# Four sum banks with two transpose banks, and another order of VectorE's work, in the attention loop of a two-layer graph kernel

**Profiler page.** One profiled execution on the slowest core, in us unless ns is written; L12 is line 12 of the kernel. 1 busy time (PEld: TensorE's weight loads), 2 busy tenths in 40 slices (PEclk: granted clock), 3 DMA queues, 4 the chain that ended last, 5 costly groups with the idle time before them and its releaser, 6 DMA issues.

```text
span 1904.0 us, 33664 instructions
## 1 busy us (share of the span) xinstructions
PE 1648.3 (87%) x7493; PEld 1070.7 (56%) x7493; DVE 1505.1 (79%) x5076; ACT 941.5 (49%) x2711; POOL 1330.8 (70%) x1356
## 2 busy tenths in 40 slices
PE   6999999689989999897878877878788888888886
PEld 3456556456656556554544555544466567766664
DVE  8999977567578877648988888888478888888887
ACT  2422576245545545444655656656145455544443
POOL 0077777677777777756777777777577777777773
PEclk9999999699989999998999999999678877778787
DMA  6322211456646555553333333333211111111110
GB/s 202 133 90 90 90 46 51 134 137 166 167 141 165 152 157 153 156 145 104 105 107 104 106 106 106 107 104 104 77 31 34 34 34 37 33 34 37 34 34 23
DMA packets 101881, 184.23 MB, mean 97 GB/s; under 512 B 33058, under 2 KB 44812, under 8 KB 101692
## 3 DMA queue, kind: packets, MB, share of 16 engines
q0 software_dynamic: 55680, 116.29, 24.2%
q1 hardware_dynamic: 46012, 65.80, 9.8%
HBM read 125.19 MB, written 56.79 MB: 96 GB/s over the span
## 4 chain that ended last, share of the span: by engine, by line
PE 22%; POOL 14%; issue 8%; DVE 7%; DMA 5%; DVEq 2%; ACT 0%; ACTq 0%; POOLq 0%
POOL arena L470 14%; PE bank L725 9%; DMA arena<-y_rows,dst_idx 5%; PE bank L618 3%; PE bank L733 3%; DVE acc L1221 2%; PE turn L725 2%; DVE zbuf L1363 1%; DVEq L334 1%; PE bank L503 1%; PE turn L606 1%; DVE arena L1392 1%; DVE zbuf L1369 0%; PE turn L520 0%; PE turn L522 0%
## 5 line engine op out<-in xcount | busy, mean ns | idle before, releaser
L470 POOL DMA_INDIRECT arena<-y_rows,dst_idx x782 | 761.1, 973 | 269.1 <-issue 211.1
L618 PE MATMUL bank<-arena,hot 128*128 x1664 | 483.2, 414 | 131.3 <-DMA arena<-y_rows,dst_idx 86.0
L470 POOL DMA_INDIRECT arena<-attention_rows,src_idx x391 | 383.1, 980 | 131.8 <-issue 108.8
L618 PEld LDWEIGHTS bank<-arena,hot 128*128 128x128 f32 x1664 | 296.4, 197 | 312.8 <-issue 285.6
L1221 DVE TENSOR_TENSOR acc<-bank,acc 128x256 f32 (+1 forms) x749 | 317.1, 423 | 138.0 <-PE bank L618 71.9
L503 PE MATMUL bank<-arena,hT 128*128 128x512 f32 x700 | 334.4, 609 | 0.1
L725 PE MATMUL bank<-arena,hot 128*128 128x260 f32 x666 | 257.7, 504 | 52.2 <-DVE acc L1221 51.7
L448 POOL DMA_INDIRECT slots<-arena x176 | 184.7, 1049 | 146.5 <-DVE arena L1079 90.5
L1221 DVE TENSOR_TENSOR xb<-bank,xb 128x256 f32 x416 | 173.3, 417 | 59.6 <-PE bank L618 55.2
L750 ACT ACTIVATE arena<-arena,src_hi 128x128 f16<-128x128 f16 x392 | 145.4, 562 | 134.2 <-DVE arena L1089 134.2
L725 PEld LDWEIGHTS bank<-arena,hot 128*128 128x128 f32 x666 | 141.1, 241 | 124.2 <-issue 96.8
(11 more groups left out here) (240 smaller groups left out, 2307.6 us busy)
## 6 DMA issues: line engine op xcount, KB each, us to landing
y_rows<-arena SPq DMA_DIRECT2D x200, 256.0 KB
arena<-y_rows,dst_idx POOLq DMA_INDIRECT x782, 2.8
arena<-attention_rows,src_idx POOLq DMA_INDIRECT x391, 2.4
arena<-in_L_gnn_W SPq DMA_DIRECT2D x16, 256.0 KB, 4.7
out<-arena SPq DMA_DIRECT2D x24, 128.0 KB, 1.7
slots<-arena POOLq DMA_INDIRECT x176
xb<-in_x SPq DMA_DIRECT2D x1, 1280.0 KB, 6.2
xb<-in_x SPq DMA_DIRECT2D x1, 1152.0 KB
```

The lines of the kernel that those rows point to most:

```text
L470: pool.indirect_dma_start(out=ring[:, c % RING, :], out_offset=None, in_=table, in_offset=bass.IndirectOffsetOnAxis(ap=o.idx[:, c:c + 1], ...
L618: last = pe.matmul(sum_ps[p % 3][:, v * D:(v + 1) * D], hot[:, ring_slot(g, 2 * h + v), :], ring_rows[layer][:, bass.ds(places[2 * h + v], ...
```

**Timings so far.**

| what | value |
|---|---|
| time, median of 3 runs | 1903.48 us (1902.33 to 1906.06) |
| profiled execution, its own time | 1906.06 us |
| its span in the trace | 1904.0 us |
| PE busy (TensorE matmul) | 1648.3 us, 87% |
| DVE busy (VectorE) | 1505.1 us, 79% |
| ACT busy (ScalarE) | 941.5 us, 49% |
| POOL busy (GpSimd) | 1330.8 us, 70% |
| additions of the attention sums and of layer 1's, L1221 into acc | 749 instructions, 317.1 us |
| sums of the attention layer, L725 into bank | 666 matmul records, 257.7 us |
| gathers of attention rows, L470 | 391, 383.1 us |

**Computes.**

```python
def _L1_gnn_ref(h, W, Wl, Wr, b, edge_index):
    x = h @ W
    el = x @ Wl.T
    er = x @ Wr.T
    src, dst = (edge_index[0], edge_index[1])
    e = el[src] + er[dst]
    e = jnp.exp(jax.nn.leaky_relu(e, negative_slope=0.2))
    rowsum = jax.ops.segment_sum(e, src, num_segments=N)
    w = e / jnp.maximum(rowsum, EPS)[src]
    heads = [jax.ops.segment_sum(w[:, hd:hd + 1] * x[dst], src, num_segments=N) for hd in range(H)]
    out = jnp.stack(heads, axis=1)
    out = jax.nn.elu(out + b)
    return out.reshape(N, H * x.shape[1])
```

**Patch.** In the attention loop the sums go to four banks, one for each chunk of a group, instead of five in rotation. The bank freed by this becomes a second transpose bank, used in turn. VectorE's work of a step is put in another order: the one-hot comes first, ahead of the loads of the tile numbers, and each weighing goes ahead of the addition of the same place instead of behind the next.

```diff
@@ -137,8 +137,6 @@
         perm_ps = [t[:, :].bitcast(F32) for t in turn16]
         sum_ps = bank[0:3]
         look_ps = bank[4]
-
-        sum3_ps = bank[0:4] + [perm_ps[1]]
         y_ps = (bank[3], bank[5], perm_ps[1])
...
@@ -720,9 +718,9 @@
                             pe.wait_ge(rhs_done, 3 * g + u + 1)
                         else:
                             pe.wait_ge(rhs_act, g + 1)
-                        at_least(pe, added3, 4 * g + u - 4)
+                        at_least(pe, added3, 4 * (g - 1) + u + 1)
                         r = ring_slot(g, u)
-                        pe.matmul(sum3_ps[(4 * g + u) % 5][:, 0:AW], hot[:, r, :], arhs[:, r, :],
+                        pe.matmul(bank[u][:, 0:AW], hot[:, r, :], arhs[:, r, :],
                                   start=True, stop=True).then_inc(summed3, 1)
...
@@ -735,7 +733,7 @@
                 if s < GROUPS:
-                    turn_hot(s, turn16[0], hot3, (hotT3, s), turnT3)
+                    turn_hot(s, turn16[s % 2], hot3, (hotT3, s - 1), turnT3)
...
@@ -865,7 +863,7 @@
                 if s < GROUPS:
                     act.wait_ge(turnT3, s + 1)
                     at_least(act, looked3, s - 1)
-                    act.activation(hotT[:, s % 2, :], turn16[0][:, 0:512], ACT.Copy).then_inc(hotT3, 1)
+                    act.activation(hotT[:, s % 2, :], turn16[s % 2][:, 0:512], ACT.Copy).then_inc(hotT3, 1)
...
@@ -1404,19 +1402,18 @@
             for s in range(T3[LAST] + 2):
-
+                if s < GROUPS:
+                    at_least(dve, hot3_w, s - 3)
+                    hot_group(s).then_inc(hot3, 1)
                 g = s - 5
                 if 0 <= g < GROUPS:
                     ids = tile_ids(DVE, by_src, g)
-                for u in range(5):
-                    if u < 4 and 0 <= g < GROUPS:
+                for u in range(4):
+                    if u < 3 and 0 <= s - 3 < GROUPS:
+                        weigh(s - 3, u, places)
+                    if 0 <= g < GROUPS:
                         dve.wait_ge(summed3, 4 * g + u + 1)
-                        add_sum(4 * g + u, ids[u], sum3_ps[(4 * g + u) % 5][:, 0:AW], added3, acc, AW)
-                    if u == 0 and s < GROUPS:
-                        at_least(dve, hot3_w, s - 3)
-                        hot_group(s).then_inc(hot3, 1)
-                    if 1 <= u <= 3 and 0 <= s - 3 < GROUPS:
-                        weigh(s - 3, u - 1, places)
+                        add_sum(4 * g + u, ids[u], bank[u][:, 0:AW], added3, acc, AW)
```

**Effect.** The edit cost 0.93% of the run time.

The changed kernel takes 1920.17 us (1919.11 to 1922.24, 4 runs) against 1903.81 us (1902.33 to 1906.06, 4 runs) before: 16.4 us more, ratio 1.0093 with a 95% interval of 1.0076 to 1.0109. Forecast was plus 9 us. The profiled execution of the changed kernel took 1918.7 us, with a span of 1916.8 us.

The account below looks back on a forecast made before the run. VectorE was taken to bound the attention loop: 4 us for its order, 6 for normalisations and 3 for extra waits, less some 4 of waiting for sums, gave plus 9 us. Forecast 1912 us, 1900 to 1930; faster 0.13, same 0.22, slower 0.65.

Parts of the forecast that it names:

- VectorE sets the pace of the attention loop: Attention loop, 1395 us to the end: VectorE lost only 9.4 us to TensorE's sums; TensorE waited 51.7 us for VectorE's additions.
- the 9.4 us that VectorE was said to lose to TensorE's sums: Attention loop before the change: VectorE's waiting for TensorE's sums, of which some 4 us was expected to go.
- The second transpose bank frees nothing, and four sum banks cost little: Attention loop, TensorE: look-up already waits for ScalarE's copy before the next transposes; four banks add one addition's wait, 3 us allowed.
- plus 3 us for extra waits: Attention loop: allowance for TensorE waiting for one more addition and its last sum of a group following the last addition.
- minus 4 us of waiting: Attention loop: some 4 us of VectorE's 9.4 us of waiting for sums saved, as additions come later in the group.
- The one-hot over the register loads is worth at most 0.25 us: Head of each group on VectorE: the one-hot's 0.42 us covers 0.41 us of loads, gaining at most about 0.25 us.
- strongest case for a gain: Attention loop, VectorE: loads hide completely, 0.41 us a group; gathers limit the gain to 5.7 us, about 1898 us; faster 0.13.
- Neighbouring additions lose 0.29 us: Last two additions of a group on VectorE: the second waits for the first, 0.64 us start to start against 0.35.
- The net of an ordinary step, 0.04 us: VectorE's order in each attention group: loss at the last two additions less the one-hot's gain; 4 us lost over 104 groups.
- The normalisation straight behind an addition, 0.24 us at each of 25 tiles: Tile ends on VectorE: normalisation starts 0.59 us after an addition, against 0.35 us behind independent work; 6 us lost.
- The gathers as a floor about 5.7 us below the kernel before: End of the attention loop: last gather's row lands in about 2.4 us, so VectorE gains at most 5.7 us, about 1898 us.

**Why the forecast had the right sign and half the size.**

The forecast was 1912 us, about 9 us more than before; the kernel took 16.4 us more. The main cause of the 16.4 us is the new order of VectorE's work in the attention loop. With the new order alone, on the old banks, the kernel took 1925.1 us (ratio 1.0113); with the new banks alone, in the old order, 1905.2 us (ratio 1.0004), beside 1904.7 us for the kernel before.

Within the order, two losses outweigh one gain in an ordinary step. A step has eight large operations on VectorE of 0.42 us each: a one-hot, four additions and three weighings. The last two additions became neighbours, and each addition waits for the one before: 0.63 us from start to start instead of 0.34. The scores now come straight behind an addition, and their register load comes only after that addition's wait: 0.81 us from the last large operation to the scores instead of 0.58. Against that the one-hot is hidden under the loads of the tile numbers, which gives back 0.37 us (0.59 + 0.35 us from the last operation on the scores to the second large one became 0.09 + 0.48). Net 0.29 + 0.23 - 0.37 = 0.15 us by these medians; the whole step's median rose by 0.19 us and its mean by 0.16 us. Each loss was taken out by itself. With additions and weighings alternating, the 0.63 us fell to 0.33 and the kernel took 1909.5 us; with only the load moved ahead of the last addition, the 0.81 us fell to 0.42 and it took 1901.5 us. In both, VectorE then waited for gathered rows (21.3 and 17.4 us), so what each loss is worth by itself is read from the distances and not from the kernels' times. No run took out both.

Point by point:

- **VectorE sets the pace of the attention loop: right.** Its order alone moved the time. TensorE's waits for additions went from 51.7 us (first four banks) and 12.2 us (fifth) to 72.5 us, and the sum looked at in the changed kernel was ready 3 us before its addition. But the 9.4 us that VectorE was said to lose to TensorE's sums were hardly that: 20 of these 21 waits, and 4 more for the fifth bank, stood behind the register loads at the head of a step, with the 0.41 us that the gap has there in any case.
- **The second transpose bank frees nothing, and four sum banks cost little: right.** The banks alone measured no difference. The forecast had allowed plus 3 us for extra waits and minus 4 us of waiting, as additions come later. Neither showed: the 4 us were to come out of the misread 9.4 us. That the two terms nearly cancel is luck.
- **The one-hot over the register loads is worth at most 0.25 us: too small.** The argument was that 0.42 us of work covers a gap of 0.41 us, less a little. The load starts about 0.1 us ahead of the one-hot (1707.3 against 1707.41), and more than the distance of one operation disappears: 0.37 us. The forecast's strongest case for a gain was that these loads hide completely. They very nearly did, and the two losses were greater.
- **Neighbouring additions lose 0.29 us: right.** It is 0.63 against 0.34 us.
- **The net of an ordinary step, 0.04 us: here the forecast failed.** It priced the head of the order and its last pair, and put at nothing what comes behind the last operation. The weighing that closed a step before was worked off while the scores' register load and the instructions behind it ran. Moved forward, it left 0.23 us of that uncovered. With this term missing and the gain too small by 0.12 us, the forecast gave 0.04 us where the mean is 0.16 us: 9.3 us in 57 ordinary steps, against 2.3 us by the forecast's price.
- **The normalisation straight behind an addition, 0.24 us at each of 25 tiles: right.** It starts 0.59 us behind the addition, against 0.33 us behind a weighing in the kernel before. Steps with a normalisation grew by 0.27 us, 6.1 us in 23 steps, against 0.04 + 0.24 us forecast; that the sum fits so well is partly luck, since the head gained more than priced and the operation behind the first of the normalisation came 0.05 us later on the mean. The term takes the place of the 0.23 us of an ordinary step and does not come on top: here the scores stand 0.79 us behind a normalisation's last operation in both kernels.
- **Steps with a finished tile grew by 0.08 us**, 1.8 us in all, against 0.9 us by the forecast's price.
- **The gathers as a floor about 5.7 us below the kernel before: right in kind, too low in place.** The 5.7 us took it that the last scores can follow the last gather's landing at once, 2.4 us behind its start. With the loads moved they stood 6.0 us behind it, with additions and weighings alternating 6.2 us, and in the kernel before 8.1 us, so some 2 us were to be had and not 5.7, unless the gathers themselves took less time (from the first start to the last 500.8 us before, 497.5 us with the loads moved). No variant's median got below 1901.5 us; with the loads moved, VectorE's free steps of 3.97 us were 0.20 us shorter than before, which would be 11 us in 57 ordinary steps, and 3.2 us came of all the steps together.

The Trainium skill's page "Vector Engine (DVE) Microarchitecture Reference", section on instruction fetch and dispatch, puts an instruction's semaphore wait before its opcode is read. The traces agree: the register load started just after the waiting addition where it stood behind it (1710.4 against 1710.34), and 0.7 us before it where it stood ahead (1711.9 against 1712.58). The Trainium skill's page "VectorE: DVE Perf Modes", section "The DRAIN you can't avoid", reports of eight copies in a row that a semaphore after each of them cost nothing extra. For the operations here the measurement differs and decides: independent neighbours of 0.42 us start 0.34 us apart, two additions of which the second waits for the first 0.63 us. No run takes the wait away and leaves the additions neighbours.

**What to carry to other kernels.**

On VectorE here, where an operation stood in the order mattered as much as how long it took: an independent operation filled 0.3 us between two additions of which one waits for the other, and 0.23 us where the scores' register load stood behind the last addition's wait. Before reordering, write down for each place of the old order what it covers on both sides, at the end of the step as well as at its head. Where a load of registers must follow a waiting instruction, put the load ahead of it: this alone took the changed kernel from 1920.2 to 1901.5 us here, until the next limit, the gathers, took over.

**What the runs showed that was not expected.**

- The reason given for a wait can be wrong: 84 waits of VectorE's additions were put down to TensorE's sums, one of which had ended 3 us before. It pays to see where in a step such waits stand: all but two of the 84 stood at the last addition, and in the kernel before 24 of 25 at the first, behind its register loads.
- The gathers' own time differed with VectorE's order: 970 ns on the mean in the changed kernel, 980 before, 991 with additions and weighings alternating (gathers of over 1.0 us: 69, 95 and 107 of 391, the others 0.94 us or a little more). Profiles of kernels that share an order agree: 977 ns with the new banks in the old order; 972 ns with the new order on the old banks, and 971 ns with only the loads moved. The alternating order has one profile. What lengthens the gathers was not tried.
- One wait and its release cost 0.22 us from the end of one addition to the start of the next (1710.12 to 1710.34), where independent operations overlap by 0.08 us.
